# Gate through tanh, reciprocals and dispatch operations spread over slots, weight pieces split late, 128-row mirrored loads

**Profiler page.** How to read it: one execution, slowest core, us unless ns; L and a number is a source line. 1 busy time by engine, 2 the same in 40 slices (tenths; PEclk the granted TensorE clock), 3 DMA queues, 4 the chain that set the end, 5 groups by cost and what they waited for, 6 DMA issues and landing times. The chain is left out here.

```text
span 6025.5 us, 104787 instructions
## 1 busy us (share of the span) xinstructions
PE 5586.9 (93%) x33840; PEld 4634.6 (77%) x33840; DVE 3611.1 (60%) x6848; ACT 2848.5 (47%) x3929; POOL 2910.0 (48%) x2620
## 2 busy tenths in 40 slices
PE   8999969988988889999799999999999999999768
PEld 7888856655655566666699999999999999999645
DVE  5445445555666555555466666666666666666525
ACT  2222234434344444444466666666666666666100
POOL 1121203433444344411277777777777777777114
PEclk9999989999999999999899999999999999999889
DMA  6445453333333333343267668777787676776528
GB/s 216 167 171 191 161 151 100 109 95 109 108 113 118 105 104 97 108 118 103 85 132 152 112 131 179 136 154 149 170 210 171 133 160 125 152 133 112 155 79 277
DMA packets 477862, 836.18 MB, mean 139 GB/s; under 512 B 54033, under 2 KB 159250, under 8 KB 475003
## 3 DMA queue, kind: packets, MB, share of 16 engines
q1 hardware_dynamic: 336763, 541.88, 28.3%
q0 software_dynamic: 140928, 292.13, 27.4%
HBM read 501.54 MB, written 332.30 MB: 138 GB/s over the span
## 5 line engine op out<-in xcount | busy, mean ns | idle before, releaser
L1537 POOL DMA_INDIRECT mid_base<-e_rows,e_ox x556 | 1180.7, 2124 | 362.7 <-POOL e_ox L1532 203.3
L1645 DVE TENSOR_TENSOR e_wgu_lo<-e_wgu,e_wgu_hi 128x2048 fp32r<-128x2048 f32 x278 | 637.4, 2293 | 811.5 <-ACT e_wgu_hi L1569 765.4
L1525 POOL DMA_INDIRECT e_xg<-mid_xn,e_ix x556 | 624.9, 1124 | 338.5 <-POOL e_ix L1522 228.4
L1582 ACT CAST e_xT_hi<-e_ps_t 128x512 fp32r<-128x512 f32 x556 | 299.2, 590 | 942.5 <-PE e_ps_t L1710 942.5
L917 POOL TENSOR_TENSOR b_att<-b_o,b_den 128x512 f32<-128x512 f32 x64 | 90.5, 1415 | 1205.5 <-DVE b_den L1085 1205.5
L1723 PE MATMUL e_ps_g<-e_xT_hi,e_wgu_hi 128*128 128x256 f32 x2224 | 654.3, 294 | 12.5 <-issue 12.5
L1061 DVE CUSTOM_DVE_ANT_0 b_junk<-b_ps_s,b_mask 128x34 f32<-128x34 f32 (+14 forms) x960 | 370.3, 420 | 491.0 <-PE b_ps_s L1284 274.2
L1723 PE MATMUL e_ps_g<-e_xT_lo,e_wgu_hi 128*128 128x256 f32 x2224 | 631.3, 284 | 0.0
L1723 PE MATMUL e_ps_g<-e_xT_hi,e_wgu_lo 128*128 128x256 f32 x2224 | 630.9, 284 | 0.0
L1723 PE MATMUL e_ps_u<-e_xT_hi,e_wgu_hi 128*128 128x256 f32 x2224 | 629.5, 283 | 0.0
L1723 PE MATMUL e_ps_u<-e_xT_lo,e_wgu_hi 128*128 128x256 f32 x2224 | 629.5, 283 | 0.0
(11 more groups left out here) (243 smaller groups left out, 13891.1 us busy)
## 6 DMA issues: line engine op xcount, KB each, us to landing
b_q<-mid_q_hi SPq DMA_DIRECT2D x128, 256.0 KB
b_xT_hi<-mid_xT_hi SPq DMA_DIRECT2D x32, 1024.0 KB
b_xT_lo<-mid_xT_lo SPq DMA_DIRECT2D x32, 1024.0 KB
mid_base<-b_x SPq DMA_DIRECT2D x32, 1024.0 KB
e_wgu<-in_gate_w SPq DMA_DIRECT2D x62, 512.0 KB
e_wgu<-in_up_w SPq DMA_DIRECT2D x62, 512.0 KB
e_wd<-in_down_w SPq DMA_DIRECT2D x62, 512.0 KB
c_cell<-mid_base SPq DMA_DIRECT2D x120, 256.0 KB, 5.2
```

What stands on the lines that cost most here:

```text
L1525: pool.indirect_dma_start(xg[s][:, i, :], None, t["xn"], bass.IndirectOffsetOnAxis(ap=ix[s][:, i:i + 1], axis=0))\
L1537: pool.indirect_dma_start(t[f"base{i}"], bass.IndirectOffsetOnAxis(ap=ox[s][:, i:i + 1], axis=0), rows[s][:, i, :], None, compute_op=ALU.a ...
L1582: act.copy(xT_hi[s][:, i * DC // 2 * RB:(i + 1) * DC // 2 * RB], ps_t[i][:, :]).then_inc(xT_hi_ready, 1)
L1645: dve.tensor_tensor(wgu_lo[s][:, :], wgu[s][:, :], wgu_hi[s][:, :].bitcast(F32), ALU.subtract)\
```

**Starting point.**

| | us |
|---|---|
| median of 3 runs | 6022.81 (6013.79 to 6023.75) |
| profiled execution | 6027.26 |
| its span, first to last instruction | 6025.5 |
| PE busy | 5586.9 (93%) |
| DVE busy | 3611.1 (60%) |
| POOL busy | 2910.0 (48%) |
| ACT busy | 2848.5 (47%) |

**Reference program.**

```python
dots = einsum('bhid,bhjd->bhij', q, k) * d ** -0.5       # causal over the compressed keys
out = einsum('bhij,bhjd->bhid', softmax(dots), v)        # (4, 2048, 512)
out = fft(fft(out @ W_out + b_out, axis=-1), axis=-2).real
shared = silu(xf @ sh_gate_w) * (xf @ sh_up_w) @ sh_down_w
routed = zeros.at[tok].add(o * w)                        # o: silu(g) * u through each token's experts
x = x + out + shared + routed
```

**Modification.**

- The gate's sigmoid becomes tanh of half the value: silu(g) * u = ((tanh(g / 2) + 1) * g) * 0.5 * u, in two scalar_tensor_tensor operations.
- normalise moves to slot 0 and loses the reciprocal, which becomes four of 128 columns (invert) in slots 1 to 4; finish waits for all four.
- POOL masks the diagonal of unit u before finish(u - 1); scatters and group operations come one unit later; group operations are one in each of 12 slots rather than three in each of four.
- Weight pieces 1 to 5 are split in slots 1, 3, 7, 9 and 10 of unit 0; the constants are loaded first, raw piece 0 behind the keys and values, 4 and 5 from SP's loop.
- In stage C the mirrored rows are always loaded as 128; the first four units' mirrored stores of 127 rows become one of 112 and one of 15, and the counts that wait for stores follow.

```diff
-            load_raw(0)
...
             load_kv(0)
+            load_raw(0)
...
-            for i in range(2, 6):
-                load_raw(i)
+            load_raw(2)
+            load_raw(3)
...
+                if u == 0:
+                    load_raw(4)
+                    load_raw(5)
...
-                pool.wait_ge(rden_ready, u + 1)
+                pool.wait_ge(rden_ready, QTC * (u + 1))
+                pool.wait_ge(od_emptied, u + 1)
...
             for u in range(NU):
+                mask_diagonal(u)
                 if u:
                     finish(u - 1)
-                mask_diagonal(u)
-                g, part = u // GU_UNITS - 1, u % GU_UNITS
+                g, part = (u - 1) // GU_UNITS - 1, (u - 1) % GU_UNITS
...
-                act.activation(sg[:, :], ps_f[0][:, :], ACT.Sigmoid).then_inc(sig_ready, 1)
+                act.activation(th[:, :], ps_f[0][:, :], ACT.Tanh, scale=0.5).then_inc(tanh_ready, 1)
...
             split_w(0)
-            split_w(1)
             max_rows(0)
-            for i in range(2, 6):
-                split_w(i)
...
+                    if u == 0 and k in (1, 3, 7, 9, 10):
+                        split_w((1, 3, 7, 9, 10).index(k) + 1)
...
+
+            def invert(u, i):
                 dve.wait_ge(den_ready, u + 1)
-                dve.wait_ge(od_emptied, u + 1)
-                dve.reciprocal(den[:, :], den[:, :]).then_inc(rden_ready, 1)
+                part = den[:, i * P:(i + 1) * P]
+                dve.reciprocal(part, part).then_inc(rden_ready, 1)
...
-                dve.tensor_tensor(gated[:, :], sg[:, :], ps_f[0][:, :], ALU.mult).then_inc(g_emptied, 1)
+                dve.scalar_tensor_tensor(gated[:, :], th[:, :], 1.0, ps_f[0][:, :], ALU.add, ALU.mult).then_inc(g_emptied, 1)
...
-                dve.tensor_tensor(hT[:, :], gated[:, :], ps_f[1][:, :], ALU.mult).then_inc(h_ready, 1)
+                dve.scalar_tensor_tensor(hT[:, :], gated[:, :], 0.5, ps_f[1][:, :], ALU.mult, ALU.mult).then_inc(h_ready, 1)
...
-                    if k == 1 and u:
+                    if k == 0 and u:
                         normalise(u - 1)
+                    if 1 <= k <= QTC and u:
+                        invert(u - 1, k - 1)
...
-                    g, part = u // GU_UNITS, u % GU_UNITS
-                    if g < NG and k >= 8:
-                        for e in range(3):
-                            group(g, part * 12 + (k - 8) * 3 + e)
+                    g, part = (u - 1) // GU_UNITS, (u - 1) % GU_UNITS
+                    if 0 <= g < NG:
+                        group(g, part * SLOTS + k)
...
-                    sp.dma_start(cell[e][0:rows, o + DIM:o + 2 * DIM], src[b, :]).then_inc(rows_in[e], 16)
+                    sp.dma_start(cell[e][:, o + DIM:o + 2 * DIM], src[b, :]).then_inc(rows_in[e], 16)
...
-                sp.dma_start(t["out"][b, :], down(n)[0:rows, :]).then_inc(out_done[e], 16)
+                if rows == P:
+                    sp.dma_start(t["out"][b, :], down(n)).then_inc(out_done[e], 16)
+                else:
+                    most = P - 16
+                    lo = slice(b.start, b.start + 2 * most - 1, 2)
+                    hi = slice(b.start + 2 * most, b.start + 2 * rows - 1, 2)
+                    sp.dma_start(t["out"][lo, :], down(n)[0:most, :]).then_inc(out_done[e], 16)
+                    sp.dma_start(t["out"][hi, :], down(n)[most:rows, :]).then_inc(out_done[e], 16)
```

More of the change, by code:

```diff
@@ L644, in stage_b @@
         x = sb("x", [P, TPB, DIM])
-        sg = sb("sg", [P, TB])
+        th = sb("th", [P, TB])
         gated = sb("gated", [P, TB])
@@ L706, in stage_b @@
         u_filled = sem("u_filled")
-        sig_ready = sem("sig_ready")
+        tanh_ready = sem("tanh_ready")
         g_emptied = sem("g_emptied")
@@ L862, in _ @@
                 .then_inc(const_in, 16)
+            sp.dma_start(ident[:, :], t["ident"]).then_inc(const_in, 16)
+            sp.dma_start(mask[:, :], t["key_mask"]).then_inc(const_in, 16)
             sp.dma_start(nullv[:, :], t["null_v_col"]).then_inc(const_in, 16)
@@ L884, in _ @@
                     load_kv(u // NCH + 1)
+                if u == 0:
+                    load_raw(4)
+                    load_raw(5)
                 if gate and s:
                     store_x(s - 1)
-                if u % GU_UNITS == 0 and 2 <= u // GU_UNITS + 1 < NG:
+                if u % GU_UNITS == 1 and 2 <= u // GU_UNITS + 1 < NG:
                     load_group(u // GU_UNITS + 1)
@@ L982, in null_exponent, with half_tanh @@
                 act.activation(p_null[:, :], ps_t[i % 2][:, :], ACT.Exp, scale=SCALE).then_inc(t_emptied, 1)
-            def sigmoid(s, j):
+            def half_tanh(s, j):
                 n = s * HJ + j
@@ L1006, in _ @@
                     if gate and k % 4 == 2:
-                        sigmoid(s, k // 4)
+                        half_tanh(s, k // 4)
                     if gate and k in (5, 9):
@@ L1016, in _ @@
                     if not gate and k == 2:
-                        sigmoid(s, 3)
+                        half_tanh(s, 3)
                     if not gate and k == 4:
@@ L1174, in _ @@
             dve.memset(nm[:, :, :].bitcast(F32), 0.0)
-            split_w(0)
             dve.wait_ge(const_in, 16 * 6)
@@ L1189, in _ @@
             negate(0)
-            split_w(1)
+            split_w(0)
             place_null(1)
@@ L1253, in _ @@
                             negate(u + 1)
+                    if u == 0 and k in (1, 3, 7, 9, 10):
+                        split_w((1, 3, 7, 9, 10).index(k) + 1)
                     if k == 9 and u % NCH == 0 and 2 <= u // NCH + 1 < ITEMS:
                         place_null(u // NCH + 1)
-                    g, part = u // GU_UNITS, u % GU_UNITS
-                    if g < NG and k >= 8:
-                        for e in range(3):
-                            group(g, part * 12 + (k - 8) * 3 + e)
+                    g, part = (u - 1) // GU_UNITS, (u - 1) % GU_UNITS
+                    if 0 <= g < NG:
+                        group(g, part * SLOTS + k)
             down_out(2 * NSTEP - 1, 3)
             normalise(NU - 1)
+            for i in range(QTC):
+                invert(NU - 1, i)
         @block.tensor
@@ L1840, in unit, with stored @@
             lo = (2 * b + 1) * SEQ - k1[1]
-            return rows, slice(k1[0], k1[1] + 1, 2), slice(lo, lo + 2 * rows - 1, 2)
+            return rows, slice(k1[0], k1[1] + 1, 2), slice(lo, lo + 2 * P - 1, 2)
+        def stored(e, rounds):
+            return 32 * rounds + (16 if e < BATCH else 0)
         def up(n):
@@ L1863, in load_rows @@
                 else:
-                    sp.wait_ge(out_done[e], 32 * (n // RING))
+                    sp.wait_ge(out_done[e], stored(e, n // RING))
                 for i, src in enumerate((t["base0"], t["base1"])):
@@ L1912, in _ @@
             for e in range(RING):
-                sp.wait_ge(out_done[e], 32 * len(range(e, NU_, RING)))
+                sp.wait_ge(out_done[e], stored(e, len(range(e, NU_, RING))))
             sp.wait_ge(last_done, 16 * BATCH)
```

4 lines of the change are left out of this document (1 added, 3 removed).

**Estimate beforehand.** It took PE to bound the experts, slow issues behind 127-row loads stage C, and chiefly row-maxima waits to delay stage B. Terms -85, -12, -56, -8, -6 sum to -167: 6027.3 becomes 5860, median 5856 us, range 5780 to 5925.

**Effect.** The edit saved 2.9% of the run time.

The changed kernel takes 5844.36 us (median of 8 runs, 5840.75 to 5859.71) against 6023.43 us: a ratio of 0.9708 with a 95% interval of 0.9695 to 0.9721. The forecast was 5856, in a range of 5780 to 5925. The profiled run took 5848.43 us, with a span of 5846.7: 178.8 us less than the 6025.5 of before. The table cuts both spans at the same instructions of PE. "Units 3 to 62" runs from one turn of the maxima (slot 10, L1293 before, L1300 after) to another.

A forecast was written before the change was run, and what follows sets the result against it.

The forecast's parts named there:

- Stage C, -85: Output stage: without slow issues behind 127-row loads, the 32 units run at PE's pace; -85 us, bounds -40 and -88.
- the short stores at their near end: Output stage: 112- and 15-row stores taken to cost nothing behind them; the other end would keep some 40 us of stalls.
- Start-up, -12: Start of stage B: moving weight pieces removes PE's 11.10 us wait for b_mx; -12 us, bounds -4 and -16.
- Reciprocal, -56: Stage B on DVE: four pieces shorten PE's waits for row maxima; -56 us, bounds 0 and -93.
- Rival (f): Stage B: each new DVE operation drags a pause behind it, so the reciprocal's 56 us are gone; 5912 us, 3%.
- Tanh, -8: Stage B on ScalarE: table loads go, but PE shows them only waiting for b_p_null; -8 us, bounds 0 and -12.
- Rival (d): Stage B on ScalarE: the table loads stay despite tanh; 5864 us, 6%, within the forecast's spread.
- POOL and the dispatch operations, 0: Stage B: new POOL order, scatters and dispatch operations one unit later; 0 us, bounds -78 and +45.
- (a): Stage B: the burst of scatters paces the unit, so 48 units gain nothing from the reciprocal; 5901 to 5925 us, 18%.
- (b): Stage B: the later burst falls where late signals cost nothing, saving half of 156 us; 5778 us, 15%.
- (e): Stage B: the burst runs into the unit's end, delaying the turned maxima; slower than 6027 us, 3%.
- Clock, -6: Rounds with scatters: shorter stalls lessen PE's extra time for the same matmuls; -6 us, bounds 0 and -30.

The follow-up runs named there:

- p_mid3: The changed kernel with three of a unit's ten or eleven scatters put between mask_diagonal(u) and finish(u - 1) on POOL; ratio 0.9507 to the kernel before.

**Why the prediction came out as it did.**

- **Stage C, -85: measured -80.6.** The mechanism holds, rows and undone parts agree. The estimate that all units run at PE's pace missed one gap of 9.99 us, for which DVE's addition beside POOL is the cause that the rows show; the prediction had no term for that and had put gaps of over 6 us down as a sign against it. The choice to cost the short stores at their near end held for the split ones: no single issue of the output units is over 2 us.
- **Start-up, -12: measured -13.6 in the profiles**, but by other steps than the prediction's. Of the 11.1 us, 3.8 come back as the wait that the prediction named as a condition (a piece's DMA is late, PE waits for that piece), some 3 more as longer waits for q's DMA (6.0 for 4.3) and for b_hT_lo (2.1 for 0.6) ahead of unit 3, and 9.6 come from an earlier first score, which it had taken as nothing. Other profiles of kernels with the new order of loads begin at 792.4 to 798.9, so that part is 3 to 10 us.
- **Reciprocal, -56: mis-sized, 32 us by the time when undone.** The piece was 944 ns where 952 were worked out. Without the 11.1 of the start, b_mx fell from 93.3 to 11.2, 82 us, and 40 of them came back as b_hT_lo, a wait that the prediction had named as the price but put at nothing in the sum: -42 in PE's waits, which the 32 us agree with within their uncertainty. Rival (f) did not come about: the row maximum at 2533.06 starts 0.08 us before the piece at 2532.20 ends. So the pause that the Trainium skill's VectorE: DVE Perf Modes ("The DRAIN you can't avoid") tells of isn't seen between these two.
- **Tanh, -8: mis-sized, about -43 by the time and 3.7 us in each round without scatters.** The step that failed is "PE shows the loads only where it waits for b_p_null": undone in the changed kernel, the loads show in 55 waits for b_p_past too. The likely reason is that a list of waits names what came last, and what a stall of 1.5 us covers isn't in it; how much the loads cost in the kernel before was not tried. Rival (d) did not come about: one table load is left in stage B.
- **POOL and the dispatch operations, 0: this step failed.** It is two terms of opposite sign, neither of which was in the sum. Masking ahead of finish is worth 0.0133, 80 us, though part of that only repairs what the late finish would have done. The dispatch operations in every slot, undone on p_mid3, cost 4.5 us in a round with scatters, some 54 us in units 3 to 62 (1794.4 for 1740.2, three in the middle in both). The sentence "The dispatch operations shift one unit and so do the scatters: nothing." looked at the shift and not at the slots into which the operations go, although the reciprocal's paragraph had found these slots too full by 0.2 us each.
- **Rivals.** (a) came true in a small part at most: of the 8.1 us that a round without scatters gained, one with them gained 5.6 (135.4 to 129.8), so the price of the scatters rose from 12.7 us in a round to 15.2, or to 13.6 to 15.6 over the four kernels in which it is alike. (b), that another place of the burst gives back half of 13 x 12, is right as a mechanism, not for this change: p_mid3 does it, with 6.3 us of 15.2 left. (e) did not come about: its wait, for b_q behind the turned maxima, is there, but with 15.7 us in all.
- **Clock, -6.** PE's busy time for the same matmuls fell from 1447.1 to 1425.9 us in units 3 to 50, where the mean granted clock rose from 0.968 to 0.975, and from 316.2 to 307.5 in units 52 to 62, where it rose from 0.985 to 1.000. By the clock alone that would be some 9 and 5 us, an estimate from these numbers: larger than forecast. The other 16 us of busy time have another cause, which stays open, and all of it is part of what the rounds above gained.

The total came within 12 us because the misses have both signs, which is luck: the reciprocal gave 24 us less than its term, the tanh 35 more, masking first 80 more and the dispatch operations took 54. The parts were measured by undoing one at a time, the last on p_mid3, and needn't add up to the whole. The parts show the misses where the total hides them: a round without scatters takes 114.6 us, where the prediction had 118 to 119.

**What to carry to other kernels.**

A list of waits prices only what comes last; a cost that fits under a stall can come out as soon as the stall goes, so price every operation of an engine again against the shorter slot, not against the list. Spreading work over slots helps only if the slots have room: sum each engine's operations slot by slot, and put movable ones where it idles. And when a step that starts a burst of DMAs moves, ask in which slots the burst will then end; here the same scatters cost 1.7 to 19.9 us in a round.

**What the runs showed of the hardware that was not expected.**

- While POOL's indirect DMAs run, signals come late to DVE, and the price hangs on what waits for them there: the excess of a round with scatters over one without goes from 1.7 (116.3 to 114.6) to 19.9 us (136.0 to 116.1) for the same DMAs. Why the signals are late was not tried.
- DVE's tensor_tensor on two SBUF tiles (split_h, L1107 after) takes 1.15 us beside POOL's multiply in the rows above. Over stage B, after, the 32 that overlap finish by more than 0.1 us average 1.16 us, the 48 that overlap scatters alone 0.69 us. In the kernel before 16 of them took 1.29 us, so this is not new with the change, but over all 128 the time above 0.69 us rose from 9.6 to 20.0 us. The addition of 7.03 us in stage C looks like the same thing. So an engine off the path, moved in time, went with a longer operation on it; no run took the overlap away by itself.
